# Gathers of the attention layers: one row buffer given back by each scatter, one gate operation ahead of each gather

**Profiler page.** The page is one execution under the profiler, slowest core; times in us unless marked ns, Lnnn a source line. Parts: engine busy times, 40 slices in busy tenths (PEclk is TensorE's granted clock), DMA queues, the critical chain, the costliest instruction groups (busy, mean ns, idle before and its releaser), DMA issues. The chain is left out here.

```text
span 6797.9 us, 85274 instructions
## 1 busy us (share of the span) xinstructions
PE 5111.3 (75%) x20083; PEld 3318.8 (49%) x20083; DVE 4956.2 (73%) x10851; ACT 2093.8 (31%) x5847; POOL 3645.9 (54%) x4669
## 2 busy tenths in 40 slices
PE   1358999999995788788857777776767777776482
PEld 1244444444455666666633433343446565564272
DVE  3947999999984577777765555555567888887847
ACT  1026888888863211111120000000211111111342
POOL 2004555555530688888707777775077777773000
PEclk7578999999998777877876677766967778777896
DMA  3032222222223444444323333332144333332201
GB/s 124 0 115 82 85 85 85 85 85 85 84 77 116 114 111 110 112 112 111 107 78 103 103 104 103 103 103 77 49 137 109 102 102 103 102 103 70 60 7 39
DMA packets 332327, 618.98 MB, mean 91 GB/s; under 512 B 94543, under 2 KB 207469, under 8 KB 331519
## 3 DMA queue, kind: packets, MB, share of 16 engines
q0 software_dynamic: 171200, 474.81, 25.2%
q1 hardware_dynamic: 153546, 133.33, 6.4%
q10 hardware_dynamic: 7200, 6.56, 0.3%
HBM read 554.07 MB, written 67.57 MB: 91 GB/s over the span
## 5 line engine op out<-in xcount | busy, mean ns | idle before, releaser
L290 POOL DMA_INDIRECT G<-table,ib x1760 | 1718.2, 976 | 411.7 <-issue 404.6
L1283 POOL DMA_INDIRECT G<-table,srcI x880 | 833.4, 947 | 998.9 <-ACT zt L1307 592.3
L548 PE MATMUL pM<-G,one 128*128 128x260 f32 (+1 forms) x3520 | 1103.7, 444 | 230.8 <-DVE G L413 165.5
L423 DVE TENSOR_TENSOR acc<-acc,pM 128x260 f32 (+1 forms) x1760 | 758.6, 431 | 352.9 <-PE pM L548 214.6
L655 PE MATMUL pM<-G,one 128*128 128x256 f32 x1760 | 813.8, 569 | 251.0 <-issue 144.5
L193 POOL DMA_INDIRECT G<-table,ib x880 | 843.8, 959 | 234.9 <-issue 233.3
L1407 PE MATMUL pM<-zt,one 128*128 128x512 f32 x1760 | 934.4, 612 | 3.7 <-DVE zt L1355 2.1
L548 PEld LDWEIGHTS pM<-G,one 128*128 128x128 f32 x3520 | 665.9, 211 | 535.8 <-DVE acc L423 253.0
L1307 ACT ACTIVATE zt<-G,a4S 128x128 f32<-128x128 f32 x2640 | 857.4, 390 | 0.0
L655 PEld LDWEIGHTS pM<-G,one 128*128 128x128 f32 x1760 | 383.5, 261 | 667.7 <-DVE one L628 457.6
L635 DVE TENSOR_TENSOR acc<-acc,pM 128x256 f32 x880 | 370.6, 421 | 411.5 <-PE pM L655 407.1
(11 more groups left out here) (299 smaller groups left out, 7036.4 us busy)
## 6 DMA issues: line engine op xcount, KB each, us to landing
G<-table,ib POOLq DMA_INDIRECT x2640, 2.8
far<-step_rec SPq DMA_DIRECT2D x224, 64.0 KB
G<-table,srcI POOLq DMA_INDIRECT x880, 2.8
table<-row SPq DMA_DIRECT2D x100, 128.0 KB, 1.7
table<-row SPq DMA_DIRECT2D x50, 132.0 KB, 1.7
table<-row SPq DMA_DIRECT2D x50, 130.0 KB, 1.9
base<-aux SPq DMA_DIRECT2D x50, 128.0 KB, 1.8
bs<-base SPq DMA_DIRECT2D x50, 128.0 KB, 2.5
```

What stands on the lines that cost most here:

```text
L290: pool.indirect_dma_start(G[:, par * C + j, 0:ROW], None, tab, bass.IndirectOffsetOnAxis(ap=ib[:, par * C + j:par * C + j + 1], axis=0)).t ...
L423: nc.vector.tensor_tensor(to, to, pM[j % R][:, :], ALU.add).then_inc(s_acc, 1)
L548: nc.tensor.matmul(pM[j % R][:, :], one[:, par * C + j, :], G[:, par * C + j, :], start=True, stop=True).then_inc(s_m, 1)
L1283: pool.indirect_dma_start(G[:, k % GS, :], None, table[0], bass.IndirectOffsetOnAxis(ap=srcI[:, k:k + 1], axis=0)).then_inc(s_g[k % GS], 16)
```

**Old kernel.**

| what | before |
|---|---|
| device time, median of 3 runs | 6804.76 us (6799.82 to 6806.38) |
| profiled execution: time | 6799.63 us |
| profiled execution: span | 6797.9 us |
| TensorE matmul busy | 5111.3 us (75%) |
| VectorE busy | 4956.2 us (73%) |
| ScalarE busy | 2093.8 us (31%) |
| GpSimd busy | 3645.9 us (54%) |
| gathers of layers 1 and 3 | 1760, mean 976 ns, 1718.2 us busy, 411.7 us idle before them |
| gate operations of layers 1 and 3 | 880, median 184 ns |

**Reference program.**

```python
# layer 1 (4 heads, 256 features); layer 3 is alike with 8 heads and self loops
z = jnp.einsum('nd,hdf->nhf', h, W)
e = jax.nn.leaky_relu(es[src] + ed[dst], SLOPE)
m = jax.ops.segment_max(e, dst, num_segments=N)
ex = jnp.exp(e - m[dst])
denom = jax.ops.segment_sum(ex, dst, num_segments=N)
alpha = ex / denom[dst]
out = jax.ops.segment_sum(alpha[:, :, None] * z[src], dst, num_segments=N)
```

**Change tried.** In both attention layers the wait for the scatters and the gate stood once before each group of four gathers, with a second gate, without a wait, before the third gather of the group. Now every gather has its own wait, for the scatter of its own buffer alone, and its own gate. That makes 32 gates a chunk where there were 16. The group's semaphore of the landed rows, `s_g`, stays; ScalarE's wait on `s_i` is counted anew and names the same point, the first gate of the chunk.

```diff
-                ib, gate = se.sb("ib", [P, 2 * C], I32), se.sb("gate", [1, 6 * C4])
+                ib, gate = se.sb("ib", [P, 2 * C], I32), se.sb("gate", [1, 2 * C + 1])
...
                         def gather(a_, par, n_a, n_b):
-                            for q in range(n_a // 4):
-                                if q == 0:
+                            for j in range(n_a):
+                                if j == 0:
                                     pool.wait_ge(s_ib, a_ + 1)
-                                freed(pool, s_m, C * a_ - 2 * C + 4 * q + 4)
-                                w = par * C4 + q
-                                pool.tensor_tensor(gate[0:1, w:w + 1], gate[0:1, 3 * C4:3 * C4 + 1], gate[0:1, 3 * C4:3 * C4 + 1], ALU.mult).then_inc(s_i, 1)
-                                for j in range(4 * q, 4 * q + 4):
-                                    if j % 4 == 2:
-                                        v = 4 * C4 + w
-                                        pool.tensor_tensor(gate[0:1, v:v + 1], gate[0:1, 3 * C4:3 * C4 + 1], gate[0:1, 3 * C4:3 * C4 + 1], ALU.mult).then_inc(s_i, 1)
-                                    pool.indirect_dma_start(G[:, par * C + j, 0:ROW], None, tab,
-                                                            bass.IndirectOffsetOnAxis(ap=ib[:, par * C + j:par * C + j + 1], axis=0)
-                                                            ).then_inc(s_g[par * C4 + q], 16)
+                                freed(pool, s_m, C * a_ - 2 * C + j + 1)
+                                w = par * C + j
+                                pool.tensor_tensor(gate[0:1, w:w + 1], gate[0:1, 2 * C:2 * C + 1], gate[0:1, 2 * C:2 * C + 1], ALU.mult).then_inc(s_i, 1)
+                                pool.indirect_dma_start(G[:, par * C + j, 0:ROW], None, tab,
+                                                        bass.IndirectOffsetOnAxis(ap=ib[:, par * C + j:par * C + j + 1], axis=0)
+                                                        ).then_inc(s_g[par * C4 + j // 4], 16)
...
-                                act.wait_ge(s_i, 2 * C4 * a_ + 1)
+                                act.wait_ge(s_i, C * a_ + 1)
```

**Predicted.** GpSimd's gather loop was taken to bound layer 1; 6804.8 + 42 (layer 1) + 1.5 (first chunk of layer 3) = 6848 us, between 6822 and 6864 us in 8 of 10 cases.

**Outcome.**

| what | before | after |
|---|---|---|
| device time, median of 8 runs | 6804.75 us (6798.33 to 6806.38) | 6836.20 us (6833.39 to 6838.18) |
| profiled execution: time | 6799.63 us | 6842.17 us |
| profiled execution: span | 6797.9 us | 6840.4 us |
| GpSimd busy | 3645.9 us | 3847.6 us |
| VectorE busy | 4956.2 us | 4955.3 us |

A forecast was written before the change was run, and what follows sets the result against it.

The forecast's parts named there:

- The prediction's first step: Layer 1: GpSimd gathers without pause and sets the pace; VectorE idles 0.98 and 0.99 us for a chunk's last row.
- The price of a gate: Layer 1's gather loop: 0.98 + 0.03 + 0.18 + 0.15 = 1.34 us a gather against 1.295, 0.045 to 0.05 us more.
- The way out that the prediction named: Layer 1: the added gate disappears in the 0.30 us between two gathers, time stays 6805 us; within 0.2%: 0.13.
- the first chunk of layer 3: Layer 3's first chunk, which VectorE does wait for, loses 1.5 us.
- The term mis-sized: Layer 1: 0.045 to 0.05 us a gather, over 880 gathers 40 to 43 us, entered as 42 us.
- The waits cost nothing: Layer 1: the extra waits cost nothing themselves, since GpSimd is late and the scatters it asks for are done.
- the earlier release wins nothing: Layer 3: giving rows back after one scatter starts gathers some 2 to 3 us earlier, but nobody waits: no gain.
- Layer 3 has room: Layer 3: GpSimd waits 4.2 to 4.6 us a chunk; its loop grows to 43 us and fits the 46.6 us chunk.

**Why the prediction held, and where its size was off.**

**The main cause.** In layer 1 the time of a chunk (32 gathers of 128 rows) is the time in which GpSimd issues its gathers, and the change puts 16 more gate operations a chunk into that loop. The chunk grew from 41.75 to 43.14 us, the layer by 38 us in the profiles, and VectorE's wait for the last row of a chunk from 0.6 to 2.0 us on average. With the added gates alone, and the buffers given back four at a time as before, the kernel took 6835.47 us against 6802.33 us; with the finer waits alone 6803.45 us. That shows the cause.

**The prediction's first step: GpSimd sets the pace in layer 1.** Right. It was read from the 1 us in which VectorE waited for the last row before, and from a stretch of GpSimd's timeline without a pause. Half of the chunks before had no such wait, since VectorE is nearly as slow as GpSimd. The prediction knew of such chunks (some 0.5 us shorter, it says), but the two that it shows are of the other half. What holds for the whole layer is that behind its first gate GpSimd never stands still for a semaphore beyond the 0.15 us that lie ahead of every gated gather. Taking half of the gates out made the kernel 23 us faster (14 to 30), and VectorE's waits for rows vanished. That shows the bound from the other side, and how near the next one is: VectorE's own chunk is then 41.06 us, 0.7 us under the chunk of before. Towards slower the whole price was felt, towards faster only those 0.7 us a chunk.

**The price of a gate: a gather takes 1.34 us from start to start in place of 1.295 us.** Right: two gathers took 2.68 us from start to start after, 2.59 us before. The step was put together from durations in the trace of before (gather behind a gate 0.98, gap 0.03, gate 0.18, gap 0.15 us), and no two gated gathers in a row existed there. The 0.30 us between two ungated gathers don't hide the gate: with a gate in between, the gap is 0.02 + 0.18 + 0.15 = 0.35 us, and the gather behind it takes 0.98 us where it would take 0.95 us. So a gate adds about 0.09 us to the loop, half of its own 0.18 us. The way out that the prediction named, that the gate disappears in the gap and the time stays at 6805 us, is refuted by the 6835.47 us of the kernel with the gates alone.

**The size.** The prediction put 0.045 to 0.05 us on each of layer 1's 880 gathers, 42 us in all, and 1.5 us on the first chunk of layer 3: +43 us, 6848 us. The times say +33 us (25 to 40), 6836 us. The term mis-sized is layer 1's. From its first gate to its last scores layer 1 took 1169.1 us in the profile of before, and 1171.3 and 1171.6 us in the profiles of two other kernels whose layer 1 has the gates of before (the finer waits alone; the change in layer 3 alone). With a gate for every gather it took 1207.5 us after the change and 1203.9 us with the gates alone. So the gates cost 32 to 38 us there, 0.037 to 0.044 us a gather.

Part of what the prediction put on top is rounding: 0.045 us times 880 is 39.6 us. The rest lies in rows that were quiet. By them 32 gathers take 41.4 us before (1.295 us each) and 42.9 us after (1.34 us each), and the measured chunks are longer than that in both kernels: 41.75 to 41.84 us in the three profiles with the old gates, 43.03 and 43.14 us with the new. One part of this is gates that take longer than their usual 0.18 us: what they take beyond it adds up to 6.8 to 10.7 us over layer 1 with the old gates, and to 4.7 and 4.9 us with the new. So this loss did not grow with the number of gates; it fell by 2 to 6 us, which no row of before could tell.

The first chunk of layer 3, which VectorE waits for in full, grew by 1.2 us, close to the 1.5 us. The two profiled executions are 42.5 us apart. Of that, 38.4 us lie in layer 1, 0.3 us in layer 3, and nearly 4 us in stages that the change doesn't touch (1.7 us ahead of layer 1, 1.9 us between the two layers): this is how much two single executions can differ without a cause in the change.

**The waits cost nothing, and the earlier release wins nothing.** Right. In layer 1 GpSimd is late, and the scatters that it asks for are done. In layer 3 it starts a chunk's gathers about 2.5 us earlier (the prediction said 2 to 3), but they were done long before VectorE asked for the rows: no scores of a full chunk waited for a row there after the first chunk, before or after. With the waits alone the ratio was 1.0001 (0.9992 to 1.0011).

**Layer 3 has room.** Right: the loop grew by over 1 us a chunk, GpSimd's wait for the scatters fell from 3.0 to 5.0 us to mostly 2.5 to 2.8 us, and the chunk stayed at 46.7 us (46.6 after). With the whole change in layer 3 and none in layer 1 the kernel took 6803.44 us, ratio 1.0001 (0.9991 to 1.0011).

**What to carry to other kernels.**

Before a loop gets one more small operation, find out for each stage whether that loop sets the pace, by asking whether its consumer stands idle just before it takes the loop's last result; here the same edit cost 32 to 38 us in one layer and about 1 us, in the first chunk alone, in the next. Look at more than two chunks: where producer and consumer are nearly equally fast, the wait is there in some and not in others. Price the operation by what it does to the distance between two starts of the costly operation, not by its own duration: here 0.09 us for a 0.18 us operation. Giving a buffer back earlier is worth something only where the producer both waits for it and is late for its consumer, and here no stage had both.

**What the runs showed of the hardware.**

The gate has one element, yet its length depends on what VectorE does at that moment. The timeline of the kernel before, layer 1, around one stretched gate:

```profile
3260.62 0.42 DVE L402 TENSOR_TENSOR acc<-acc,fS 128x256 f32 x1
3260.63 0.46 POOL L289 TENSOR_TENSOR gate<-gate 1x1 f32<-1x1 f32 x1
3261.24 0.98 POOL L290 DMA_INDIRECT G<-table,ib  x1 [0.15 <-issue]
```

The gate began 0.01 us behind a VectorE operation of 0.42 us that reads both of its inputs from SBUF, and ended 0.05 us after it, taking 0.46 us in place of 0.18 us; the gather behind it came 0.28 us late. In 12 of layer 1's 28 chunks before, a gate began during this operation of VectorE, and took 0.45 to 0.47 us each time. In those chunks the 32 gathers took 41.9 to 42.1 us, in the others 41.5 to 41.8 us; so it is one reason why the measured chunk is longer than the quiet rows make it. In the same layer 116 gates began with at least 0.25 us still to run of a VectorE operation that has one input in SBUF and the other in PSUM (L413 `G<-G,pX` and L423 `acc<-acc,pM`), and every one of them took 0.18 to 0.19 us. The Trainium skill, page "SBUF — State Buffer", section "Who interferes with whom", says that a VectorE instruction with two SBUF inputs contends with a GpSimd instruction that reads SBUF, and that the second to come is held until the first is done. This trace agrees, with 0.46 us against 0.18 us, and with the 116 gates that were not stretched. No kernel here was made to remove the collision, so the cause is read from the overlaps of the trace and not shown by an experiment.

A gate that really had to wait for its semaphore was followed by a longer gap: in layer 3 of the kernel after, the gather behind the gate that began at 5610.33 us came after 0.48 us of idle time in place of 0.15 us:

```profile
5611.00 0.98 POOL L286 DMA_INDIRECT G<-table,ib  x1 [0.48 <-issue]
```

It was so behind each of the 17 gates of that layer that waited over 1 us for the scatters. The first gate of a chunk that didn't wait, in layer 1 and in the first chunks of layer 3, was followed by the 0.15 us. It happens once a chunk, in the layer that has the slack for it.
